# RMS norm of the queries on a compact block, and its second half spread over two units of the attention

### Which function is being tuned?

```python
def rmsnorm(x, g, eps=1e-05):
    var = jnp.mean(jnp.square(x), axis=-1, keepdims=True)
    return x * jax.lax.rsqrt(var + eps) * g
...
q = (hidden_states @ Wq).reshape(B, Sq, H, D)      # per core: 56 queries, 16 heads, 128 values
k = (encoder_hidden_states @ Wk).reshape(B, Skv, H, D)   # 1500 keys
v = (encoder_hidden_states @ Wv).reshape(B, Skv, H, D)
q = rmsnorm(q, gq)
k = rmsnorm(k, gk)
scores = jnp.einsum('bqhd,bkhd->bhqk', q, k) * scale
attn = jax.nn.softmax(scores, axis=-1)
out = jnp.einsum('bhqk,bkhd->bqhd', attn, v)
```

### Which lines change?

The sums of squares no longer go to all 128 partitions. Four products with the squares as the stationary operand and a single column of ones put the 448 sums of a half into a block of 112 partitions by 4 columns. Variance, Ln, Exp and the Newton step work on that block, in buffers of their own. Four transposes of a broadcast column then spread the result to 128 partitions (`query_spread`), ScalarE copies it out (`query_rows`), and VectorE multiplies the folded queries by it as before. For the first half, ScalarE's Ln and Exp move ahead of a weight conversion (`wq_high(0, 1, 1)`) and the folded queries' conversion ahead of `wkT0_highs(1)`. For the second half, the sums move behind the last keys and the fold ahead of them; Ln and Exp move into step 1 of the first unit, the Newton step into step 2, the spread behind the scores of step 3, the row copy into step 4, the product into step 5; the split of the folded queries into high and low parts moves into the second unit.

```diff
-        qvar, qtmp = q_region[:, 0:H * T], q_region[:, H * T:2 * H * T]
+        QP = H // 4
+        qvar, qtmp, qrc = [sb(n, [2 * T, 2, QP]) for n in ("qvar", "qtmp", "qrc")]
...
                     scores(u, p)
+                    if u == 0 and p == 3:
+                        query_spread(1)
...
             def query_norms(i):
 
                 pe.wait_ge(q_sq, i + 1)
-                pe.matmul(bank(PV_BANKS[i])[:, 0:QH], ones[:, :], qsq[:, i * QH:(i + 1) * QH],
-                          start=True, stop=True).then_inc(qss_ps, 1)
+                for j in range(QP):
+                    c = i * QH + j * 2 * T
+                    mm = pe.matmul(bank(PV_BANKS[i])[0:2 * T, j:j + 1], qsq[:, c:c + 2 * T], ones[:, 0:1],
+                                   start=True, stop=True)
+                mm.then_inc(qss_ps, 1)
+
+            def query_spread(i):
+
+                pe.wait_ge(q_rstd, i + 1)
+                for j in range(QP):
+                    mm = transpose(bank(PV_BANKS[i])[:, j * 2 * T:(j + 1) * 2 * T],
+                                   qrc[:, i, j:j + 1].broadcast_to([2 * T, 128]))
+                mm.then_inc(qss_ps, 1)
...
             fold_first(0)
-            for i in range(KT + 2, KT + 6):
+            for i in range(KT + 2, KT + 4):
+                keys(i)
+            query_spread(0)
+            for i in range(KT + 4, KT + 6):
                 keys(i)
             queries(0, 1, bank(QUERY_BANKS[1]))
-            for i in range(KT + 6, KT + 8):
+            for i in range(KT + 6, KT + 10):
+                keys(i)
+            fold_first(1)
+            for i in range(KT + 10, 2 * KT):
                 keys(i)
             query_norms(1)
-            for i in range(KT + 8, 2 * KT):
-                keys(i)
-            fold_first(1)
...
                 if u == 0:
-                    weights = [(2, folded_high, 1), (3, wk_high, 3)]
+                    weights = [(1, query_r0, 1), (3, wk_high, 3), (4, query_rows, 1)]
...
                 elif u == 1:
-                    weights = [(PAIRS, value_high, 0), (PAIRS, value_high, 1)]
+                    weights = [(0, folded_high, 1), (PAIRS, value_high, 0), (PAIRS, value_high, 1)]
...
             def query_r0(i):
 
-                c = slice(i * QH, (i + 1) * QH)
                 act.wait_ge(q_var, i + 1)
-                act.activation(qtmp[:, c], qvar[:, c], ACT.Ln).then_inc(q_ln, 1)
+                act.activation(qtmp[:, i, :], qvar[:, i, :], ACT.Ln).then_inc(q_ln, 1)
                 act.wait_ge(q_ln, i + 1)
-                act.activation(qrb[:, c], qtmp[:, c], ACT.Exp, scale=-0.5).then_inc(q_r0, 1)
+                act.activation(qrc[:, i, :], qtmp[:, i, :], ACT.Exp, scale=-0.5).then_inc(q_r0, 1)
+
+            def query_rows(i):
+
+                act.wait_ge(qss_ps, 2 * i + 2)
+                act.activation(qrb[:, i * QH:(i + 1) * QH], bank(PV_BANKS[i])[:, 0:QH], ACT.Copy).then_inc(q_r0, 1)
...
             square(KT)
+            query_r0(0)
             wq_high(0, 1, 1)
-            query_r0(0)
             square(KT + 1)
             key_r0(0)
-            for i in range(KT + 2, KT + 4):
-                square(i)
+            square(KT + 2)
+            query_rows(0)
+            square(KT + 3)
+            folded_high(0)
             wkT0_highs(1)
-            folded_high(0)
...
-            query_r0(1)
             for u in range(NG):
                 step(u)
...
-                    if u == 0 and p == 1:
-                        query_scale(1)
+                    if u == 0 and p == 2:
+                        query_newton(1)
                     if u == 0 and p == 3:
                         wk_low(3)
+                    if u == 0 and p == 5:
+                        query_scale(1)
+                    if u == 1 and p == 2:
                         folded_low(1)
...
             def query_var(i):
-                dve.wait_ge(qss_ps, i + 1)
-                dve.tensor_scalar(qvar[:, i * QH:(i + 1) * QH], bank(PV_BANKS[i])[:, 0:QH], 1.0 / HD, 1e-5,
+                dve.wait_ge(qss_ps, 2 * i + 1)
+                dve.tensor_scalar(qvar[:, i, :], bank(PV_BANKS[i])[0:2 * T, 0:QP], 1.0 / HD, 1e-5,
                                   ALU.mult, ALU.add).then_inc(q_var, 1)
 
+            def query_newton(i):
+
+                dve.wait_ge(q_r0, 2 * i + 1)
+                newton(qrc[:, i, :], qvar[:, i, :], qtmp[:, i, :], q_rstd)
+
             def query_scale(i):
 
                 c = slice(i * QH, (i + 1) * QH)
-                dve.wait_ge(q_r0, i + 1)
-                newton(qrb[:, c], qvar[:, c], qtmp[:, c], q_rstd)
-                dve.wait_ge(q_rstd, i + 1)
+                dve.wait_ge(q_r0, 2 * i + 2)
                 dve.wait_ge(qk_ps, i + 1)
                 dve.tensor_tensor(qkf[:, c], bank(QUERY_BANKS[i])[:, 0:QH], qrb[:, c], ALU.mult).then_inc(qkf_ready, 1)
...
             query_var(0)
+            query_newton(0)
             key_sum(PAIRS - 1)
             key_var(0)
             query_scale(0)
...
             key_sum(PAIRS + 2)
+            key_sum(PAIRS + 3)
             query_var(1)
-            key_sum(PAIRS + 3)
```

### What does the profiler show before the change?

How to read it: one execution, slowest core, us unless ns; L and a number is a source line. 1 busy time by engine, 2 the same in 40 slices (tenths; PEclk the granted TensorE clock), 3 DMA queues, 4 the chain that set the end, 5 groups by cost and what they waited for, 6 DMA issues and landing times.

```text
span 235.0 us, 4510 instructions; the slowest of 8 cores (228.1 to 235.0 us)
## 1 busy us (share of the span) xinstructions
PE 180.8 (77%) x1817; PEld 146.6 (62%) x1817; DVE 173.0 (74%) x288; ACT 136.7 (58%) x250; POOL 115.8 (49%) x77
## 2 busy tenths in 40 slices
PE   6298788956788783975199769799488989699695
PEld 6155455734457683865178524688488878589495
DVE  2429899999979899499985678536863868854454
ACT  2477968744458899472026178328467697745052
POOL 2033697646477395299960400099404719063300
PEclk9769799999999999799769999679859999899999
DMA  3899976996000910000000000099500000000000
GB/s 51 279 225 306 279 177 200 336 260 231 3 0 4 400 45 0 0 3 0 0 1 3 1 1 3 0 300 386 240 0 0 3 0 3 0 1 3 0 3 13
DMA packets 6445, 22.09 MB, mean 94 GB/s; under 512 B 1317, under 2 KB 3353, under 8 KB 5401
## 3 DMA queue, kind: packets, MB, share of 16 engines
q1 hardware_dynamic: 6425, 21.81, 29.5%
HBM read 21.75 MB, written 0.06 MB: 93 GB/s over the span
## 4 chain that ended last, share of the span: by engine, by line
DVE 42%; PE 28%; issue 10%; ACT 8%; DMA 6%; SPq 3%; POOL 2%; POOLq 0%; DVEq 0%; ACTq 0%
DVE macc L1341 13%; PE banks L597 8%; DMA wq_sb<-wq 6%; DVE S L1325 5%; PE banks L568 4%; PE banks L499 4%; DVE S L1356 3%; DVE ssq L1295 3%; ACT S L983 2%; PE banks L524 2%; DVE macc L1344 2%; ACT S L1024 2%; PE banks L504 2%; DVE ff_region L1441 2%; POOL ff_region L435 2%
## 5 line engine op out<-in xcount | busy, mean ns | idle before, releaser
L597 PE MATMUL banks<-ctxN,S 125*112 125x129 f32 x384 | 57.4, 297 | 8.2 <-ACT S L983 8.2
L597 PEld LDWEIGHTS banks<-ctxN,S 125*112 125x112 f32 x384 | 50.3, 193 | 12.1 <-ACT S L983 11.1
L568 PE MATMUL banks<-qk,ctxT 128*125 128x224 f16 x288 | 36.8, 269 | 8.7 <-DVE S L1325 8.2
L524 PE MATMUL banks<-key_region,ctxT 128*125 128x512 f16 x144 | 37.9, 406 | 5.0 <-DVE ctxT L1544 4.3
L983 ACT ACTIVATE S<-S 125x672 f32<-125x672 f32 x32 | 24.0, 761 | 24.6 <-DVE S L1356 24.4
L568 PEld LDWEIGHTS banks<-qk,ctxT 128*125 128x125 f16 x288 | 30.5, 141 | 12.4 <-DVE S L1325 10.8
L1341 DVE TENSOR_TENSOR macc<-macc,S 125x448 f32<-125x448 f32 x32 | 28.9, 902 | 5.0 <-ACT S L1024 4.3
L524 PEld LDWEIGHTS banks<-key_region,ctxT 128*125 128x125 f16 x144 | 20.0, 146 | 16.6 <-DVE key_region L1421 4.7
L1356 DVE TENSOR_TENSOR S<-S,banks 125x672 f32<-125x672 f32 x26 | 21.8, 847 | 3.0 <-PE banks L499 1.5
L420 POOL TENSOR_TENSOR key_region<-key_region,gu_hi_sb 128x1760 f16<-128x1760 f32 x4 | 14.0, 3530 | 18.7 <-ACT gu_hi_sb L955 18.7
L1024 ACT ACTIVATE S<-banks,mbias 125x224 f32<-125x224 f32 x48 | 18.2, 455 | 7.8 <-PE banks L568 7.7
(11 more groups left out here) (195 smaller groups left out, 379.9 us busy)
## 6 DMA issues: line engine op xcount, KB each, us to landing
wq_sb<-wq SPq DMA_DIRECT2D x8, 512.0 KB, 15.1
key_region<-gu SPq DMA_DIRECT2D x2, 1760.0 KB, 15.5
vo_region<-wo SPq DMA_DIRECT2D x1, 2048.0 KB, 13.1
key_region<-wo SPq DMA_DIRECT2D x1, 2048.0 KB, 9.8
ff_region<-wd SPq DMA_DIRECT2D x1, 1664.0 KB, 8.2
key_region<-wk SPq DMA_DIRECT2D x4, 256.0 KB, 12.3
key_region<-wkt SPq DMA_DIRECT2D x2, 512.0 KB, 13.8
ff_region<-fct SPq DMA_DIRECT2D x1, 1024.0 KB, 18.8
```

Source lines behind the costliest of these rows:

```text
L524: mm = pe.matmul(b[0:KP, :], ctxT16[:, lc, t * KP:(t + 1) * KP], wk16[:, lw, g * HG * HD:(g + 1) * HG * HD], start=(n == 0), stop=(n == 2))
L568: mm = pe.matmul(b[0:KP, j * QG:(j + 1) * QG], ctxT16[:, lc, t * KP:(t + 1) * KP], qk16[:, lq, c], start=(n == 0), stop=(n == 2))
L597: mm = pe.matmul(averages[:, j, :], S[:, u % 2, t, j * 2 * T:(j + 1) * 2 * T], ctxN[:, t, :], start=(t == 0), stop=(t == KT - 1))
```

### How fast was the old version?

| | us |
|---|---|
| time before, median of 3 runs | 237.03 (236.52 to 237.46) |
| the profiled execution's own time | 236.81 |
| its span on the slowest core (core 1) | 235.0 |
| spans of the eight cores | 228.1 to 235.0 |
| PE, weight loads, DVE busy | 180.8 (77%), 146.6 (62%), 173.0 (74%) |
| ACT, POOL busy | 136.7 (58%), 115.8 (49%) |
| share of the chain that ended last: DVE, PE, ACT | 42%, 28%, 8% |

### What happened to the run time?

Change in run time: +1.2%.

The changed kernel takes 239.60 us (median of 18 runs) beside 237.44 us for the kernel before on the same chips. The ratio is 1.0118, 95% interval 1.0084 to 1.0151: it is slower by 1.2%. The forecast was 234.0 us, between 231.4 and 236.4. Times in this document are medians of all runs, while ratios leave out the slow runs of both kernels (half of the cores slower at a lower clock, or the run more than 1.5% above the kernel's fastest), so a ratio is not the quotient of the times beside it.

A forecast was written before the change was run, and what follows sets the result against it. VectorE was taken to set the pace from the first half's norm until the second unit's scores. Terms 1.0 + 2.2 + 0.2 - 0.4 gave 3.0 us faster: 234.0 us, between 231.4 and 236.4.

The forecast's parts named there:

- The price of the short steps: Norm of the folded queries: three Newton steps on the 112x4 block priced at 0.6 us together.
- the relief of VectorE in the first half: First half's norm: shorter Newton steps free VectorE of 3.2 us, of which only 1.0 us was credited.
- TensorE's in-order wait at the second spread: TensorE waiting in order when it spreads the second half's result: 0.4 us taken off the gain.
- the 2.2 us of the second half "in full": Second half's Newton steps, inside the first unit bound by VectorE: the whole 2.2 us saved counts as gain.
- Moving the second half's low part to the next unit only shifts work: Low part of the second half's folded queries, moved to the second unit: no gain or loss counted.
- The 1.0 us credited to the first half: Before the first scores: 1.0 of 3.2 us reaches the end, given the four-engine route and ScalarE's squares behind it.
- The 0.2 us for the second variance: Ahead of the first score, where VectorE was held to be late: 0.2 of about 0.4 us saved counts.
- The rival that was named: Spread, row copy and later fold-weight conversion delay first scores by 4 us; kernel takes 238.5 us; chance of slower 0.10.

### Why was the prediction wrong?

The main cause, in one sentence: the change is worth having, but three pieces of work (the second half's spread, its low part and its fold) were put at places where an engine that works in order makes other work wait, and with those three places alone put right the kernel took 234.41 us, 1.8% less than the kernel before (ratio 0.9824, 0.9761 to 0.9887), where the change as made took 240.53 us on the same chip, 1.1% more (ratio 1.0111, 1.0052 to 1.0170).

- **The price of the short steps was right.** The prediction put three Newton steps on the compact block at 0.6 us and the relief of VectorE in the first half at 3.2 us. They took 0.16 to 0.17 us each, and VectorE was busy 3.16 us less in that stretch on the core compared. That the two totals agree so well is in part luck: the two variances there also fell, from 0.61 us to 0.14 and 0.16, and the first half's low part rose from 0.61 to 2.18.
- **The step that failed most: TensorE's in-order wait at the second spread, taken as 0.4 us, and with it the 2.2 us of the second half "in full".** The wait was 2.40 us, and the prediction did not follow what stands behind it on TensorE: two key tiles, from there two squares and a key-weight conversion on ScalarE, from there a step of VectorE, which then stood idle 2.33 us on this core and 2.1 to 3.1 us on the eight. The first unit became 1.6 us longer (19.7 to 21.3 us) instead of 1.8 shorter (2.2 minus 0.4). With the spread behind the key tiles VectorE's wait there was gone, and with all three places put right the unit took 19.2 us. So even well placed the second half's 2.2 us came to 0.5 us in this unit. VectorE's busy time in it fell no more than that (18.3 us on one core before, 17.8 on one there), though 2.8 us of Newton steps and the low part had left it, because other instructions took longer: one Newton step on the compact block took 1.11 us in place of 0.16, while GpSimd ran, and one of the keys' norm 1.26 us in place of 0.21.
- **"Moving the second half's low part to the next unit only shifts work" was wrong.** There it took 1.68 us in place of 0.61 (on six of eight cores; on two it had taken 1.69) and stood ahead of a subtraction, an exponential and a product. The second unit became 1.3 us longer (19.5 to 20.8 us). With only this instruction moved to the end of the unit it took 0.61 us, in time that VectorE had idle, and the unit 19.5 us on the cores at a like clock.
- **The 1.0 us credited to the first half was given away by a move that the prediction passed over.** The stretch from ScalarE's squares of the first half to the first score became 0.2 us shorter in the median (18.1 to 17.9 us), and 0.6 us on the four cores where TensorE did not stand idle or at half its clock ahead of that score (17.5 us). The diff also moved the second half's fold ahead of the last two key tiles, where TensorE waited 1.97 us for VectorE. That the first score hangs on those tiles could be read from the trace before: there it began less than 0.1 us after the last of their squares on seven of eight cores. With the fold put back the stretch took 16.4 us on three cores and 17.5 us as the median; on the other five TensorE stood 0.5 to 4.0 us ahead of the first score with no releaser named. Part of that gain is TensorE's clock: twelve key products ahead of the first score took 3.77 us on core 2 before, partly at half the clock, and 2.75 us at the full clock on core 1, where the stretch was 17.0 us. So with the fold put back the first half gained 0.6 to 1.7 us on those three cores, and the credit of 1.0 us lies inside that.
- **The 0.2 us for the second variance had no ground on most cores.** The prediction had VectorE late for the first score. In the trace before, VectorE waited 1.1 to 2.2 us for that score on seven of eight cores, as on core 2:

```profile
39.08 0.62 DVE L1325 TENSOR_TENSOR S<-banks,krstd 125x448 f32<-125x448 f32 x1 [1.24 <-PE banks L568]
```

- **The rival that was named did not happen as named.** It had the first scores start 4 us late and the kernel take 238.5 us. Counted from the squares of the first half they started 0.2 us earlier. The place was right in kind (the spread holds up keys and squares), but in the first unit, not ahead of it; that its time came near the measured 239.6 us is luck.

The losses of the first two units come to 2.9 us, that of the third unit at its lower clock to 0.7, and the gain ahead of them to 0.2; the kernel lost 2.2 us by the medians of its runs. In the profiles the part behind the first gelu was 2.1 us shorter after the change. Nothing was edited there; TensorE's mean granted clock from the gelu to the end was 0.91 on core 2 before and 0.96 after. Windows of core 2, before and after, each starting about 8 us behind the first gelu:

```profile
146.00:150.00 4.00, 3.57 (x35) 3.38 (x36) 1.58 (x6) 1.19 (x1) 0.77 (x2) 0.50 0.43 113
```

```profile
152.00:156.00 4.00, 2.55 (x21) 2.05 (x18) 1.89 (x6) 0.76 (x2) 2.18 (x3) 1.00 0.48 160
```

Before, the granted clock is 0.50 there (1.2 GHz), after, it is 1.00 (2.4 GHz). That this makes up the 2.1 us is read from two profiles and was not tested.

What stays open: how much of the gain belongs to the compact norm itself and how much to work that the diff moved with it. With only the first half normed on the compact block, and the second as before, the kernel took 239.66 us beside 239.75 (ratio 1.0051, 0.9984 to 1.0119): no gain shows, at a lower clock, and with a first unit of 21.7 us in which VectorE was busy 20.4 us (18.3 to 19.8 before). Its instructions with two inputs in SBUF take longer beside GpSimd's, and when they meet shifts with every move; that is a cause beside the three places, and no run here holds it fixed. And the profiled stretches account for 2.4 us of what the kernel with the three places put right gains up to its end (the median of the cores' spans is 232.4 us before and 230.0 us there), where its timing gains 3.7 us (238.06 to 234.41); the execution that was profiled, at 236.97 us, was one of its longer ones.

### What carries over to other kernels?

When an instruction that waits for another engine is put into the in-order list of a third, read on from it: whatever stands behind it in that list, on each engine in turn, pays the wait, and the price is the idle time at the end of that chain, not the wait's own length. A relief of the busiest engine counts only up to the next thing that releases the stage, so look in the trace before for what the stage's first instruction followed by a tenth of a microsecond. Small work that is moved goes into a gap that the profile shows, such as ahead of a wait that is there anyway, and not ahead of an instruction that others wait for.

### What did the runs show of the hardware?

- An instruction of VectorE with two inputs in SBUF took much longer while GpSimd ran: the low part of the folded queries took 0.61 us in a gap and 1.68 us (second unit) or 2.18 us (first half) beside GpSimd's instructions, while the subtraction with one input in PSUM kept its 0.84 us beside them. A shorter instruction stream on VectorE did not remove these waits; other instructions met them, short ones too: a step on 112x4 elements took 1.11 us in place of 0.16. The Trainium skill, page "SBUF — State Buffer", section "Who interferes with whom", says that a VectorE instruction with two SBUF inputs contends with a GpSimd instruction that reads SBUF, and one with at most one SBUF input does not (outside the two-port modes); the trace agrees.
- After the 2.40 us wait at the spread, six key products took 2.31 us in place of 1.46 us; the granted clock was 0.60 on average over them, that is, mostly at 0.50 (1.2 GHz). The kernel before had a wait of 2.77 us at about the same place on this core and took 2.61 us for its six products at 0.53, so this was not what the change cost.
- On some cores of the kernel with the three places put right TensorE stood still ahead of the first score for longer than any engine's work explains. On core 7:

```profile
41.65 1.35 PE L569 MATMUL banks<-qk,ctxT 128*125 128x224 f16 x6 [3.99 <-issue]
```

The profile names no releaser for these 3.99 us; on four other cores the wait was 0.5 to 1.9 us. The program has a wait for the load of the context at that place. An earlier start thus may meet a load that was hidden before; the profile has no landing time for that load, and this was not tried.
